# Attention of a four-layer block: 64-row score tiles in float32, softmax with queries on partitions, values stationary

**Profiler page.** One profiled execution on the slowest core, in us unless ns is written; L12 is line 12 of the kernel. 1 busy time (PEld: TensorE's weight loads), 2 busy tenths in 40 slices (PEclk: granted clock), 3 DMA queues, 4 the chain that ended last, 5 costly groups with the idle time before them and its releaser, 6 DMA issues. The chain is left out here.

```text
span 1110.8 us, 19628 instructions
## 1 busy us (share of the span) xinstructions
PE 961.9 (87%) x6296; PEld 851.7 (77%) x6296; DVE 746.6 (67%) x2143; ACT 398.7 (36%) x722; POOL 238.8 (21%) x326
## 2 busy tenths in 40 slices
PE   4665229988799999999999999999977999999996
PEld 2344218878688988888998889888876888888885
DVE  7688784347557887788877788877626644665453
ACT  2334003343333444434444334444323333233331
POOL 5114173021212322323323223212112000000000
PEclk9895559999899999999999999999997999999999
DMA  9100036655502221122210222210100000000000
GB/s 303 45 1 0 3 98 196 166 166 148 163 1 45 43 45 24 22 43 42 43 38 5 43 43 42 43 30 11 40 1 1 1 10 10 10 9 0 11 10 19
DMA packets 42015, 54.84 MB, mean 49 GB/s; under 512 B 5760, under 2 KB 32736, under 8 KB 40544
## 3 DMA queue, kind: packets, MB, share of 16 engines
q1 hardware_dynamic: 39904, 49.86, 17.7%
q0 software_dynamic: 2048, 4.20, 1.3%
HBM read 26.77 MB, written 10.22 MB: 33 GB/s over the span
## 5 line engine op out<-in xcount | busy, mean ns | idle before, releaser
L1001 DVE TENSOR_REDUCE mx<-ring 128x2 f32<-128x512 f32 (+1 forms) x192 | 123.3, 684 | 8.0 <-PE ring L1244 4.6
L1289 PE MATMUL ps_out<-vv,pt_both 128*128 128x96 f32 x512 | 100.1, 277 | 9.6 <-ACT ot L1115 9.0
L1109 ACT ACTIVATE pt_both<-ps_scores 128x1024 f32<-128x1024 f32 x64 | 65.6, 1025 | 112.9 <-PE ps_scores L1271 112.6
L1115 ACT ACTIVATE ot<-ps_out 128x512 f32<-128x512 f32 x64 | 38.2, 598 | 187.3 <-PE ps_out L1300 187.0
L992 DVE SCALAR_TENSOR_TENSOR qx<-ring,qx 64x512 fp32r<-64x512 f32 x128 | 88.2, 689 | 19.3 <-ACT qx L1103 16.8
L781 POOL TENSOR_SCALAR_AFFINE_SELECT pt_both<-pt_both 128x512 f32<-128x512 f32 x64 | 41.2, 644 | 278.2 <-ACT pt_both L1109 278.0
L1290 PE MATMUL ps_out<-vv,pt_both 128*128 128x96 f32 x512 | 99.8, 277 | 0.0
L1291 PE MATMUL ps_out<-vv,pt 128*128 128x96 f32 x512 | 99.8, 277 | 0.0
L1289 PEld LDWEIGHTS ps_out<-vv,pt_both 128*128 128x128 f32 x512 | 79.5, 193 | 15.2 <-issue 12.4
L1103 ACT ACTIVATE qx<-ring 64x512 fp32r<-64x512 f32 x128 | 75.6, 591 | 12.0 <-PE ring L1197 10.3
L1291 PEld LDWEIGHTS ps_out<-vv,pt 128*128 128x128 f32 x512 | 78.6, 194 | 0.0
(11 more groups left out here) (304 smaller groups left out, 2544.1 us busy)
## 6 DMA issues: line engine op xcount, KB each, us to landing
qm<-qx SPq DMA_DIRECT2D x16, 1024.0 KB, 7.2
w1b<-in SPq DMA_DIRECT2D x46, 256.0 KB, 3.1
sorted_x<-zero SPq DMA_DIRECT2D x1, 2944.0 KB, 12.7
xin<-sorted_x SPq DMA_DIRECT2D x46, 64.0 KB, 2.9
sorted_y<-res SPq DMA_DIRECT2D x46, 64.0 KB, 2.8
xs<-in SPq DMA_DIRECT2D x4, 512.0 KB, 6.0
w<-in SPq DMA_DIRECT2D x1, 2048.0 KB, 18.0
w<-in SPq DMA_DIRECT2D x2, 1024.0 KB, 8.1
```

Source lines behind the costliest of these rows:

```text
L1001: dve.reduce_max(mx[:, at:at + heads], ring[(5 + m) % 3][:].rearrange("p (e j) -> p e j", e=heads), AX.X).then_inc(q["ring_read"], 1)
L1109: act.activation(pt0[g % 2][:], ps_s[:, 0:2 * 512], ACT.Exp).then_inc(q["exp_ready"], 1)
L1289: pe.matmul(first, pt0[g % 2][:, e * W:e * W + P], keys0, start=True, stop=True, skip_group_check=True)
```

**Starting point.**

| what | value |
|---|---|
| median of three runs | 1111.34 us (1107.2 to 1111.53) |
| profiled execution, its own time | 1112.57 us |
| its span in the profile | 1110.8 us |
| TensorE busy with matmuls, share of the span | 961.9 us, 87% |
| VectorE busy | 746.6 us, 67% |
| ScalarE busy | 398.7 us, 36% |
| GpSimd busy | 238.8 us, 21% |
| TensorE busy, 500 to 800 us (attention) | 290.9 of 300 us |
| granted TensorE clock, 500 to 800 us | 1.00 |

**Computes.**

```python
def _L1_attn_ref(x, w_q, w_kv, w_out, ln_g, ln_b, lno_g, lno_b):
    scale = DIM_HEAD ** (-0.5)                     # DIM_HEAD = 64, HEADS = 16, n = 256
    xn = _layernorm(x, ln_g, ln_b)
    q = jnp.einsum('bnc,ec->bne', xn, w_q)
    k, v = jnp.split(jnp.einsum('bnc,ec->bne', xn, w_kv), 2, axis=-1)
    q = q.reshape(b, n, HEADS, DIM_HEAD).transpose(0, 2, 1, 3) * (scale * sqrt(scale))
    sim = jnp.einsum('bhid,bjd->bhij', q, k * sqrt(scale))
    sim = jnp.where(causal_mask, max_neg, sim)
    attn = softmax(sim, axis=-1)
    out = jnp.einsum('bhij,bjd->bhid', attn, v)
    out = jnp.einsum('bne,ce->bnc', out.transpose(0, 2, 1, 3).reshape(b, n, 1024), w_out)
    return _layernorm(out, lno_g, lno_b)
...
x = x + _layernorm(_L1_attn_ref(_layernorm(x), ...))
```

**Change tried.** The scores are computed once, in plain float32, with queries on partitions. A work unit holds 1024 columns in two banks of the accumulator memory: 8 heads of the first 128 queries against 128 keys, or 4 heads of the second 128 queries against 256 keys; a sequence has 6 units. Two heads of a pair stand on partitions 0 to 63 and 64 to 127, and their score matmuls contract 64 rows each and go to two banks. The causal mask is added by a float32r matmul. VectorE takes the negated maxima of a unit, ScalarE makes the exponentials head by head with the maximum as bias and the row sum as accumulated output, VectorE inverts the sums, GpSimd multiplies head by head, TensorE turns the weights in 128x128 blocks (48 in a sequence), ScalarE copies them out of the accumulator memory in four of the six units and VectorE in two, and the values are the stationary operand of 64 columns, with even heads going to partitions 0 to 63 and odd heads to 64 to 127. The copies of the high query parts and of the maxima by DMA, the high and low parts of the attention's operands, and the masking on GpSimd are gone. While one unit's scores are made, the one two before it is turned and the one three before it is multiplied with the values. The loads of the feed-forward weights wait for the last expert tile.

```diff
-            UNITS = 18
+            UNITS = 6
+            FIRST = (2, 5)
+            T_DVE = (1, 3)
...
# VectorE
+                    def largest(b, u):
+                        heads = heads_of(u)
+                        dve.wait_ge(q["s_made"], b * UNITS + (u + 1))
+                        dve.reduce_max(neg[u % 2][:, 0:heads], banks_of(u).rearrange("p (e k) -> p e k", e=heads), AX.X,
+                                       negate=True).then_inc(q["max_ready"], 1)
+                    def invert(b, u):
+                        heads = heads_of(u)
+                        dve.wait_ge(q["exp_done"], b * UNITS + (u + 1))
...
+                        dve.reciprocal(rec[u % 2][:, 0:heads], tot[u % 2][:, 0:heads]).then_inc(q["rec_ready"], 1)
+                    def copy_turned(b, u):
...
+                        dve.tensor_copy(pt[u % 2][:], ps_t[:]).then_inc(q["t_dve"], 1)
...
+                        for u in range(UNITS):
+                            invert(b, u)
+                            if exists(b, u + 1):
+                                largest(*unit(b, u + 1))
+                            if u - 1 in T_DVE:
+                                copy_turned(b, u - 1)
+                            if u == 0 and later(b, 2):
+                                tail_third(dve, b - 2)
+                            if u == 1 and within(b, 2):
+                                feed_first(b + 2, slot)
+                            if u == 3 and within(b, 2):
+                                feed_second(b + 2, slot)
+                            if u == 4 and later(b, 1):
+                                tail_first(dve, b - 1)
+                            if u == 5 and later(b, 1):
+                                tail_second(dve, b - 1)
+                            if u == 5 and within(b, 2):
+                                normalise(b + 2, slot)
...
# GpSimd
-                    def mask(b, g):
...
+                    def weigh(b, u):
+                        heads, size = heads_of(u), 1024 // heads_of(u)
+                        pool.wait_ge(q["rec_ready"], b * UNITS + (u + 1))
...
+                        for j in range(heads):
+                            v = pb[u % 3][:, j * size:(j + 1) * size]
+                            last = pool.tensor_scalar(v, v, rec[u % 2][:, j:j + 1], 1.0, ALU.mult, ALU.mult)
+                        last.then_inc(q["norm_ready"], 1)
...
# ScalarE
+                    def exponent(b, u):
+                        heads, size = heads_of(u), 1024 // heads_of(u)
+                        act.wait_ge(q["max_ready"], b * UNITS + (u + 1))
...
+                        s = banks_of(u)
+                        for j in range(heads):
+                            c = slice(j * size, (j + 1) * size)
+                            last = act.activation(pb[u % 3][:, c], s[:, c], ACT.Exp, bias=neg[u % 2][:, j:j + 1],
+                                                  accum_out=tot[u % 2][:, j:j + 1])
+                        last.then_inc(q["exp_done"], 1)
...
+                    def window(b, slot, u):
...
+                        if exists(b, u - 3):
+                            take_out(*unit(b, u - 3))
...
+                        if u - 1 not in T_DVE and exists(b, u - 1):
+                            copy_turned(*unit(b, u - 1))
+                        if exists(b, u + 1):
+                            exponent(*unit(b, u + 1))
...
# TensorE
+                    def queries(n, c):
+                        ring_free(n, 2 + c)
+                        for j in range(2):
+                            last = pe.matmul(ring[:, j * W:(j + 1) * W], wq[:, (2 * c + j) * P:(2 * c + j + 1) * P], xf[:],
+                                             start=True, stop=True, skip_group_check=True)
+                        last.then_inc(q["ring_made"], 1)
+                    def scores(b, slot, u):
...
+                        for j, p in enumerate(pairs):
+                            for par in range(2):
+                                m = slice(par * DH, (par + 1) * DH)
+                                pe.matmul(s[:, par * 512 + j * size:par * 512 + (j + 1) * size],
+                                          qt[slot][m, p * W + rows:p * W + rows + P], kt[slot][m, 0:size],
+                                          start=(j == 0), stop=False, skip_group_check=True)
+                        for par in range(2):
+                            half = s[:, par * 512:(par + 1) * 512]
+                            if u in FIRST:
+                                last = pe.matmul(half, ident_r[:], causal_r[:], start=False, stop=True, skip_group_check=True)
...
+                    def turn(b, u):
...
+                        for to, of in order:
+                            last = pe.transpose(ps_t[:, to * P:(to + 1) * P], pb[u % 3][:, of * P:(of + 1) * P], ident[:])
+                        last.then_inc(q["t_made"], 1)
+                    def values(b, slot, u):
...
+                        if u in FIRST:
+                            for par in range(2):
+                                last = pe.matmul(ps_o[par * DH:(par + 1) * DH, :], v[:, 0:DH], pt[u % 2][:, par * 512:(par + 1) * 512],
+                                                 start=True, stop=True, skip_group_check=True)
+                        else:
+                            for k in range(2):
+                                for par in range(2):
+                                    c = par * 512 + k * 256
+                                    last = pe.matmul(ps_o[par * DH:(par + 1) * DH, 0:256], v[:, k * DH:(k + 1) * DH],
+                                                     pt[u % 2][:, c:c + 256], start=(k == 0), stop=(k == 1), skip_group_check=True)
+                        last.then_inc(q["pv_made"], 1)
...
+                    def window(b, slot, u):
+                        other = 1 - slot
+                        if exists(b, u + 1):
+                            nb, nu = unit(b, u + 1)
+                            scores(nb, slot if u + 1 < UNITS else other, nu)
+                        if u >= 1 or later(b, 1):
+                            turn(*unit(b, u - 1))
+                        if within(b, 1):
+                            if u == 0:
+                                turn_z(b + 1, other)
+                            elif u >= 2:
+                                queries(b + 1, u - 2)
+                        if exists(b, u - 2):
+                            nb, nu = unit(b, u - 2)
+                            values(nb, slot if u >= 2 else other, nu)
...
```

More of the change, by code:

```diff
@@ L36 @@
 PAIRS = HEADS // 2
-QG = 4
-NQ = HEADS // QG
 EPS = 1e-5
@@ L653, in program @@
             w1b = [sb(f"w1b{i}", HID, stack=ph) for i in range(WR)]
-            ht = [pt0_both[:, i * HID:(i + 1) * HID] for i in range(HR)]
+            ht = [sb(f"ht{i}", HID, stack=ph) for i in range(HR)]
             res = [sb(f"res{i}", D, stack=ph) for i in range(YR)]
[L656 to L666, removed]
+            ys = [sb(f"ys{i}", WT * D, stack=ph) for i in range(WAVES)]
+            ps_s = psum("ps_s", 4, ph)
+            ps_t = psum("ps_t", 2, ph)
+            ps_o = psum("ps_o", 1, ph)
+            ring = psum("ring", 1, ph)
+            bank_h = [ps_s[:, 1024:1536], ps_s[:, 1536:2048]]
+            bank_x = ps_t[:, 0:P]
+            bank_o = [ps_t[:, 512:512 + D], ps_o[:, 0:D]]
+            names = ["dve_done", "zb_ready", "mask_ready",
+                     "s_made", "max_ready", "exp_done", "rec_ready", "norm_ready", "t_made", "t_act", "t_dve", "pv_made", "o_read",
+                     "proj_made", "ring_made", "ring_read", "pool_turn",
                      "row_ready", "gathered0", "gathered1", "feed_own", "var_y", "pow_y", "var_x", "pow_x",
@@ L699, in within, with exists, unit, copied_by_act @@
                 return not isinstance(b, int) or b + k < B
+            def exists(b, u):
+                return not isinstance(b, int) or 0 <= b * UNITS + u < B * UNITS
+            def unit(b, u):
+                return b + u // UNITS, u % UNITS
+            def copied_by_act(b, u):
+                return b * (UNITS - len(T_DVE)) + sum(1 for v in range(u + 1) if v not in T_DVE)
+            def copied_by_dve(b, u):
+                return b * len(T_DVE) + sum(1 for v in range(u + 1) if v in T_DVE)
+            def wait_copied(eng, b, u):
+                if u in T_DVE:
+                    eng.wait_ge(q["t_dve"], copied_by_dve(b, u))
+                else:
+                    eng.wait_ge(q["t_act"], copied_by_act(b, u))
+            def heads_of(u):
+                return 8 if u in FIRST else 4
+            def banks_of(u):
+                s = (u % 2) * 1024
+                return ps_s[:, s:s + 1024]
             def sequences(attend):
@@ L715, in _ @@
                 def _(sp):
[L716 to L729, removed]
                     def load_tile(k):
@@ L789, in attend @@
-                    def attend(b, slot):
-                        mask(b, 1)
```

(166 more changed lines are left out.)

388 lines of the change are left out of this document (72 added, 316 removed).

**Effect.** Run time went down by 6.2%.

The kernel after takes 1041.9 us (median of 4 runs, 1040.5 to 1042.53) against 1111.38 us for the kernel before in the same comparison: a ratio of 0.9382, 95% interval 0.9358 to 0.9406, 69.5 us less. In the profiles the span falls from 1110.8 to 1038.7 us.

A forecast was written before the change was run, and what follows sets the result against it. TensorE was taken to bound the attention: its 25.3 us a sequence and another loop of 25 us, waiting for each other, make 31 us; 2.8 us saved times 16 is 45 of 1111.3 us, so 1066 us, range 1015 to 1145 us.

The forecast's parts named there:

- TensorE bounds the stretch: Attention of the kernel before: TensorE is the bound, busy for 290.9 of 300 us between 500 and 800 us.
- Two heads side by side halve scores and values: Attention on TensorE: a pair's heads run on array halves, scores and values halve from 10.3 us each, 25.3 us remain.
- The whole-array terms: TensorE, per sequence: turning 5.4 us, queries and projection 3.4 each, mask 1.9, keys 0.9; scores and values 10.3 each unpaired.
- The price of one instruction: Float32 projection on TensorE: 18 instructions in 1.93 us, 0.107 us each, so 0.215 us for a matmul of 128 columns.
- the 35.6 predicted: TensorE in the new attention: all terms of a sequence one after another, without pairs side by side, 35.6 us.
- Two loops of 25 us that wait for each other: New attention: TensorE's 25.3 us and the other loop's 25 us, waiting in fixed order, put at 31 us a sequence.
- the loop of exponentials, inversion and maxima: ScalarE and VectorE: 8.2 us of maxima, 10.6 of exponentials, about 1 us a unit of handover and queued work: 25 us.
- 45 us forecast: Whole program: 2.8 us saved a sequence, times 16, is 45 us of 1111.3.
- The other side, 36.5 us a sequence and 1155 us without overlap: Attention, if pairs do not overlap: 35.6 us and some waits; chance 0.35 for slower by over 0.5%.
- ScalarE at 21.4 us a sequence before the price of the sums: ScalarE in attention: 10.6 us exponentials, 4.1 turned copies, 6.7 the rest, before any price of the accumulated sums; nearly as full.
- the six maxima: Attention's maxima, per sequence: six of 1,024 columns take 8.2 us, by the reduction's 684 ns for 512.

**Why the prediction was right, and where its sum was off.**

**The main cause.** The attention was bound by TensorE before and is after, and it became shorter because matmuls of two heads on the two halves of the array run side by side. With the score matmuls put over all 128 rows the program took 1082.2 us in place of 1041.9; with the value matmuls on whole tiles as well, 1123.5 us, which is slower than the 1109.9 us of the kernel before. The half tiles are worth 81.6 us, more than the whole gain of 69.5 us; without them the new attention needs 36.1 us of TensorE a sequence, where the old one needed 33.9. And it is the neighbour that counts: with both heads on the same 64 rows the program took 1105.5 us, and four score matmuls of 256 columns took 1.92 us in place of 1.07. The Trainium skill, on its page "TensorE: Matmul & The Clock Gate", in Part 3 on packing small matmuls, states that matmuls in different tiles of the array run concurrently. The trace agrees: instructions on alternating halves start in pairs, 0.007 us apart, and eight took 1.07 us against 1.92 us on one half. For the values the pairs of starts show the same; no run put both heads' values on one half.

**TensorE bounds the stretch: right.** It was busy for 290.9 of 300 us before and for 294.5 of 300 after. With longer score matmuls it was busy for 300 of 300 and the period grew; with the matmuls that add the causal mask left out, which lightens no other engine, the program took 25.6 us less.

**Two heads side by side halve scores and values: right in kind, short in size.** Both were predicted at 5.15 us a sequence and measured at 6.45 and 6.07. The prediction halved the whole-array time and added nothing. Sixteen score matmuls of 128 columns took 2.18 us and sixteen of 256 took 4.27, not 1.7 and 3.4. A group of eight short or four long score matmuls took 1.09 or 1.07 us where the halved price gives 0.86, and a group of values 1.01 us: 0.15 to 0.2 us more for each of the twelve groups of a sequence, whatever the number of its matmuls. The starts of single instructions place it: inside a group the rate is doubled, and the group loses 0.05 to 0.1 us after its first pair and 0.09 after its last.

**The whole-array terms: right by themselves, short beside half tiles.** The price of one instruction was taken from inside a long run of the projection (0.107 us). It held where no half tile was left, with groups just as short: there the terms of a sequence came to 36.1 us against the 35.6 predicted, the queries to 3.47 against 3.4, the projection to 3.56 against 3.4, the turning to 5.23 against 5.4, scores and values to 9.63 and 10.34 against 10.3 each. (The 5.4 of the turning has no row of its own; 48 instructions at 0.107 us would be 5.1.) In the kernel after, the queries took 4.05 us and the projection 3.96, because a group beside half tiles is longer by 0.1 to 0.2 us: the same four query instructions took 0.96 us ahead of half-tile values and 0.87 ahead of whole ones. The sum had no term for that. The turning's 6.19 us are longer mostly by waits. Only the mask was short by itself, 2.52 us against 1.9, and 2.81 without half tiles.

**"Two loops of 25 us that wait for each other" come to 31 us: the step that failed.** The prediction had 25.3 us of matmuls, and added 5.7 us because TensorE and the loop of exponentials, inversion and maxima would hold each other up. The number was nearly met, 30.57, but by luck. The waits come to about 1.1 us: in the run with both heads on the same rows, where TensorE never idled, the turning and query groups took 9.16 us in place of 10.24. The other 4.2 us of the 5.3 that were missing are matmul time that the sum lacked. The other loop is hidden, though not by far: with 2.5 us of mask matmuls a sequence taken away, only about 1.4 came through.

**45 us forecast, 69.5 measured.** From 33.89 to 30.57 us a sequence is 3.3, times 16 is 53 us, against 45 by 2.8. The remainder lies at the ends of the loop, which the sum left out; the two profiled executions, 72.1 us apart, show where. The attention begins 12.7 us earlier. The two traces are still level where the first sequence is turned between the expert tiles (238.57 and 238.69 us), so the later loads of the feed-forward weights gave nothing up to there. From there on the kernel before prepared the row maxima of the first sequence between the expert tiles: by the distance between starts its twelve groups take 7.2 us of TensorE, and the first waited 2.93 us for VectorE. In the new kernel one group of scores stands there, for 1.4 us. That is 8.7 of the 12.7 us; another 2.6 lie between the last expert matmuls and the attention (4.58 us before, 1.95 after). The last 6 us lie at the first and last sequences and in the feed-forward net. These shares are read from the two traces; no run took them apart.

**The other side, 36.5 us a sequence and 1155 us without overlap: the period right, the time too high.** This was the prediction's price for pairs that do not overlap, and it lay above its own range, which ended at 1145 us. With no half tiles the period was 36.08 us, but the time was 1123.5 us, as the earlier start of the attention, left out of this sum as well, takes part of the loss back.

**ScalarE at 21.4 us a sequence before the price of the sums: close.** It was busy for 22.6 us (221.35 of 300 us, times 30.57). The reads of the sums, 110.6 us over the program, overlap with the exponentials for the most part, and ScalarE does not set the pace. By the distance between starts an exponential with its read takes 0.45 us for 256 columns and 0.34 for 128, about 12.7 us a sequence against the 10.6 predicted without the reads; the six maxima take 7.3 us (1.214 each) against 8.2. The whole loop, predicted at 25 us, was not measured by itself.

**What to carry to other kernels.**

Where heads of 64 share an array of 128, put two heads on its two halves, in rows for the scores and in columns for the values, and issue them alternately; then work it out with the measured group, not with half the whole-array time, for here four score matmuls took 56% of the time on one half and 65 to 69% of that over the whole array. Give every change between whole and half tiles a price of its own: here the price of a matmul, taken from a long run, was right until half tiles stood beside it. And when a sum needs a large allowance for waits, ask first whether the terms themselves are complete: here the waits were about 1 us a sequence, and the terms were 4 us short.

**What the runs showed of the hardware.**

Without its neighbour a half tile gained nothing inside a group: instructions of 256 columns started 0.216 us apart on one half of the rows, as they did over all 128 rows. The program was slower with both heads on one half than with all rows, 1105.5 against 1082.2 us, by the ends of the groups and what stands beside them: eight instructions and the way to the next group took 1.92 us on one half and 1.54 to 1.64 over all rows.

The partner need not be next, and TensorE did not start the matmuls strictly in the program's order. With four instructions on one half ahead of four on the other, eight took 1.08 us as in alternation (1.07); with eight ahead of eight, sixteen took 1.64 us against 1.09, and the program 1056.1 us. In both, the first instruction of the other half started 0.006 to 0.013 us after the one four ahead of it, and before others that the program puts in front of it. Whether four is the reach for other shapes, and what sets it, was not tried.

A change between whole and half tiles cost about 0.1 us at a side, in the step before it or in the first one behind it (the projection took 1.98 us between half-tile groups, 1.89 with half tiles on one side only, 1.78 between whole ones). In the trace of the kernel after, the weight loads pause there; the load of a whole-tile group that follows another starts 0.1 to 0.2 us ahead of its matmuls, at a change it starts with them:

```profile
501.77 0.63 PEld L1229 LDWEIGHTS ps_o<-pt,vv 128*64 128x64 f32 x8 [0.33 <-issue]
502.79 1.86 PEld L1239 LDWEIGHTS ps_t<-wo,ot 128*128 128x128 f32 x16 [0.39 <-issue]
```
